# A third of the query/key restacking copies issued by ScalarE instead of the sync engine

## The diff under test

For each chunk, the four copies of row group 0 (queries high with keys high) are issued by ScalarE, right after its own copy of the high part and a wait for that copy's completion. The other eight stay on the sync engine, behind VectorE's low part. The semaphores count the same totals as before.

```diff
+        def move_rows(eng, c, j, r):
+
+            h = PER * c + j
+            a, step = ((0, 2), (0, 3), (1, 1))[r]
+            src = qk_part[HD * j:HD * (j + 1), c % 2, a:a + step + 1:step, :]
+            eng.dma_start(r32(stack[HD * r:HD * (r + 1), :, h, :]), r32(src)).then_inc(stacked[h // 2], 16)
...
                         sp.wait_ge(qk_lo, at(ta, HC, c + 1))
-                        part = qk_part[:, c % 2, :, :]
                         for j in range(PER):
-                            src = part[HD * j:HD * (j + 1), :, :]
-                            h = PER * c + j
-                            for r, (a, step) in enumerate(((0, 2), (0, 3), (1, 1))):
-                                sp.dma_start(r32(stack[HD * r:HD * (r + 1), :, h, :]),
-                                             r32(src[:, a:a + step + 1:step, :])).then_inc(stacked[h // 2], 16)
+                            for r in (1, 2):
+                                move_rows(sp, c, j, r)
...
                         act.activation(qk_part[:, m % 2, 0:3:2, :],
                                        bank[2 + m][:, :].rearrange("p (a n) -> p a n", a=2),
                                        ACT.Copy).then_inc(qk_hi, 1)
+                        act.wait_ge(qk_hi, at(ta, HC, m + 1))
+                        for j in range(PER):
+                            move_rows(act, m, j, 0)
```

## The computation

```python
def layer0(x, adj):                       # attention
    q = (x @ Wq.T).reshape(b, n, 12, 32)
    k = (x @ Wk.T).reshape(b, n, 12, 32)
    v = (x @ Wv.T + bv).reshape(b, n, 12, 32)
    scores = einsum('bqhd,bkhd->bhqk', q, k) * scale + 2 * adj
    p = softmax(where(any(scores != 0), scores, -inf))
    return einsum('bhqk,bkhd->bqhd', p, v).reshape(b, n, h) @ Wo.T + bo
def layer1(h, adj):                       # graph part, twice
    for l in range(2):
        u = (h @ (h @ W_left[l].T).T  on and above the diagonal,
             h @ (h @ W_right[l].T).T below it) / sqrt(384)
        e = exp(u) * adj
        ctx = e / (e.sum(2) + 1e-10) @ (h @ W_lin[l].T + b_lin[l])
        h = relu(layer_norm(ctx, ln_a[l], ln_b[l]))
    return h
x = layernorm(x + layer0(x, adj))
x = layernorm(x + layer1(x, adj))
```

## Baseline

| what | value |
|---|---|
| median of 3 runs | 2438.82 us (2437.58 to 2442.09) |
| span of the profiled execution | 2438.0 us |
| TensorE matmuls (PE) busy | 2295.3 us, 94% |
| VectorE (DVE) busy | 1713.8 us, 70% |
| ScalarE (ACT) busy | 1483.9 us, 61% |
| chain that ended last | PE 82%, DVE 8%, ACT 4%, issue 4%, SPq 1% |
| `stack<-qk_part` copies | 1152 issues, all by the sync engine, 64.0 KB each, 2.0 us to landing (median) |

### One profiled run, no edit

One profiled execution on the slowest core, in us unless ns is written; L12 is line 12 of the kernel. 1 busy time (PEld: TensorE's weight loads), 2 busy tenths in 40 slices (PEclk: granted clock), 3 DMA queues, 4 the chain that ended last, 5 costly groups with the idle time before them and its releaser, 6 DMA issues.

```text
span 2438.0 us, 53401 instructions
## 1 busy us (share of the span) xinstructions
PE 2295.3 (94%) x16218; PEld 2117.9 (87%) x16218; DVE 1713.8 (70%) x5479; ACT 1483.9 (61%) x4831; POOL 382.5 (16%) x556
## 2 busy tenths in 40 slices
PE   6899999999999999999999999999999999999985
PEld 5788988988988988988988988988988988988985
DVE  5577777677777677777677777677777677777663
ACT  4556665556665556665556765556765556765551
POOL 0011111111111111111111111111111111111111
PEclk8899999999999999999999999999999999999997
DMA  5111222211222211222211222211222211222100
GB/s 167 46 37 39 62 62 62 46 42 37 62 62 62 46 42 37 62 62 62 46 42 36 62 62 62 46 42 36 62 62 62 47 42 36 62 62 62 38 19 14
DMA packets 132682, 128.45 MB, mean 53 GB/s; under 512 B 22052, under 2 KB 132648, under 8 KB 132648
## 3 DMA queue, kind: packets, MB, share of 16 engines
q1 hardware_dynamic: 132648, 128.03, 21.3%
HBM read 39.86 MB, written 12.58 MB: 22 GB/s over the span
## 4 chain that ended last, share of the span: by engine, by line
PE 82%; DVE 8%; ACT 4%; issue 4%; SPq 1%; POOL 1%; DVEq 0%; DMA 0%; ACTq 0%; POOLq 0%
PE bank L421 11%; PE bank L436 9%; PE bank L422 9%; PE bank L423 9%; PE bank L431 8%; PE bank L432 8%; PE bank L552 5%; PE bank L531 4%; PE bank L440 4%; PE bank L548 4%; PE bank L549 3%; PE bank L516 3%; DVE stat_b L990 1%; PE bank L591 1%; PE bank L648 1%
## 5 line engine op out<-in xcount | busy, mean ns | idle before, releaser
L717 ACT ACTIVATE prob<-prob,nmax 128x256 f32<-128x256 f32 x768 | 380.0, 497 | 0.0
L888 DVE CUSTOM_DVE_ANT_0 prob<-bank,adj_in 128x256 f32<-128x256 f32 x768 | 279.2, 420 | 52.6 <-PE bank L531 38.7
L431 PE MATMUL bank<-h_hi,w_hi 128*128 128x256 f32 x1152 | 296.8, 286 | 16.6 <-ACT h_hi L753 15.0
L712 ACT ACTIVATE junk<-prob 128x256 bf16<-128x256 f32 x768 | 309.7, 407 | 4.5 <-DVE nmax L888 2.8
L1072 POOL TENSOR_TENSOR ex<-ex,adjT 128x256 f32<-128x256 f32 x128 | 93.1, 749 | 1311.3 <-ACT ex L792 1311.3
L432 PE MATMUL bank<-h_hi,w_lo 128*128 128x256 f32 x1152 | 290.0, 281 | 0.0
L775 ACT ACTIVATE m_hi<-bank 128x512 fp32r<-128x512 f32 x192 | 113.8, 593 | 264.0 <-PE bank L436 264.0
L911 DVE TENSOR_TENSOR qk_part<-bank,qk_part 128x512 fp32r<-128x512 f32 x384 | 246.5, 683 | 32.2 <-ACT qk_part L728 28.6
L728 ACT ACTIVATE qk_part<-bank 128x512 fp32r<-128x512 f32 x384 | 206.3, 589 | 102.8 <-PE bank L531 101.6
L905 DVE TENSOR_SCALAR prob<-prob,rsum 128x256 f32<-128x256 f32 x768 | 251.0, 390 | 6.8
L431 PEld LDWEIGHTS bank<-h_hi,w_hi 128*128 128x128 f32 x1152 | 217.9, 189 | 24.4 <-ACT h_hi L753 21.1
(11 more groups left out here) (128 smaller groups left out, 6087.8 us busy)
## 6 DMA issues: line engine op xcount, KB each, us to landing
stack<-qk_part SPq DMA_DIRECT2D x1152, 64.0 KB, 2.0
xin<-in_x_dram SPq DMA_DIRECT2D x32, 384.0 KB, 3.8
x<-in_x_dram SPq DMA_DIRECT2D x32, 384.0 KB, 3.5
out_dram<-cz SPq DMA_DIRECT2D x32, 384.0 KB, 2.6
adj_in<-in_adj_dram SPq DMA_DIRECT2D x32, 256.0 KB, 2.7
prob<-in_L_gnn_Wq_dram SPq DMA_DIRECT2D x3, 192.0 KB, 2.5
prob<-in_L_gnn_Wk_dram SPq DMA_DIRECT2D x3, 192.0 KB, 3.7
prob<-in_L_gnn_Wv_dram SPq DMA_DIRECT2D x3, 192.0 KB, 4.3
```

Of the source, the lines that this page charges most:

```text
L431: pe.matmul(o, lh, rh, start=k == 0, stop=False)
L712: act.activation(junk[:, n, :], prob[:, g % 2, h % 2, n, :], ACT.Abs, accum_out=asum[:, h, n:n + 1]).then_inc(s_abs, 1)
L717: act.activation(p, p, ACT.Exp, bias=nmax[:, h, n:n + 1], scale=-1.0, accum_out=esum[:, h, n:n + 1]).then_inc(s_exp, 1)
L888: dve.tensor_tensor_reduce(prob[:, g % 2, i, n, :], bank[h % 2][:, n * N:(n + 1) * N], adj_in[:, n, :], -2.0, 3.0e38, ALU.add, ALU.min, nm ...
```

## On the chip

Change in run time: +5.8%.

| | before | after |
|---|---|---|
| median time | 2438.85 us (4 runs) | 2580.30 us (4 runs, 2578.79 to 2587.20) |
| ratio | 1 | 1.0578, interval 1.0558 to 1.0597 |
| span of the profiled execution | 2438.0 us | 2577.1 us |
| mean granted TensorE clock over the span | 0.986 | 0.958 |

The forecast was 2510 us, 2470 to 2540. The direction was right, the loss twice as large as forecast: 141 us against 71.

A forecast was written before the change was run, and what follows sets the result against it. The prediction took TensorE to bound the kernel (82% of the chain of waits). ScalarE's hold behind chunk 0 adds 31 x 2.3 = 71 us, the first turn's 2 us offset by up to 2 regained: 2438.8 + 71 = 2510 us, range 2470 to 2540.

The forecast's parts named there:

- The copies hold nobody up, so landing earlier gains at most 2 us: Stack copies on the sync engine: score weight loads waited twice, 2.0 us together, so earlier landing returns at most about 2 us.
- An issue holds ScalarE as long as the sync engine, about 0.6 us: ScalarE's sequencer: each copy issue holds it in order, ahead of its next activation, for the sync engine's 597 ns.
- A block is 2.5 us: ScalarE after each query/key chunk: four issues, 2.4 us, plus the wait for its own copy, 2.5 us three times a turn.
- 0.3 us of it is slack, so 2.2 to 2.3 us a turn: Behind chunk 0: cz ends 0.3 us before the transposes start on the chain, leaving 2.2 to 2.3 us lost a turn.
- 31 turns pay it, and the first turn about 2 us, set off against up to 2 us regained: Whole span: 31 turns with chunk and transposes lose 71 us; the first turn's 2 us is offset by up to 2.
- Chunks 1 and 2 are absorbed: ScalarE behind chunks 1 and 2: idle time follows chunk 1; chunk 2 passes on 1.5 us, taken up before l_hi.
- The step that failed: The sum over turns: 31 x 2.3 = 71 us lost, with no term for TensorE's clock.
- If ScalarE hands an issue over in 0.1 us, the time is 2440 us: Strongest opposing case, ScalarE's issues: a block is 0.5 us, slack takes most, time 2440 us; within 0.2% was given 9%.
- The rival that blames the DMA side: Experiments' rival: second queue, contention or copy timing does the harm; dummy activations would stay under 2500 us; no chance given.

## Afterwards

### Why the direction was right and the size was not

The main cause of the measured 141 us: behind the copy of chunk 0, ScalarE issues four DMA copies at 0.62 us each before it writes `cz`, and TensorE's next transposes need the bank that `cz` reads. TensorE therefore idles 2.6 us in each of 30 turns, where its waits for `cz` were 7.9 us in the whole span before and are 86.5 us now. With chunk 0's issues alone on ScalarE the kernel took 2582.9 us, with only those of chunks 1 and 2 there 2442.6 us, and with all twelve kept on ScalarE but placed behind the `h_hi` and `m_hi` copies 2437.4 us. That idle time costs twice: once as itself, and once more because the granted clock of TensorE falls to half for 3.4 or 6.8 us around 26 of the 30 gaps. With TensorE given useless matmuls to run in the gap, the changed kernel took 2525.8 instead of 2580.3 us: of the loss, 86 us are the gap itself and 54.5 us the clock.

- **"The copies hold nobody up, so landing earlier gains at most 2 us": right.** Before, score weight loads waited 2.0 us for a copy in the whole span, afterwards not at all, and no gain can be seen.
- **"An issue holds ScalarE as long as the sync engine, about 0.6 us": right.** It took 618 ns on ScalarE (median) against 597 ns, and the next activation came only behind the fourth. The Trainium skill's page "Perfetto Trace Analysis", section "DMA Instruction — HWDGE (DVE, Sync)", says that the sequencer is free for its next instruction only where the reported interval ends; the trace agrees.
- **"A block is 2.5 us": undersized.** It was 2.87 us: four issues and the gaps between them 2.54, the own wait 0.13, and 0.20 from the end of the last issue to `cz`, for which the forecast had no term. What ScalarE does in these 0.20 us the profile does not show.
- **"0.3 us of it is slack, so 2.2 to 2.3 us a turn": undersized.** The slack was there: before, the transposes came onto the chain 0.32 us after the end of `cz`, afterwards 0.05 us after it, so 0.27 us were taken up. But the four transposes on the chain took 0.67 us instead of 0.45. Before, the first of them had begun at 1270.11 us, behind the last projection matmul, and counted on the chain only from 1270.28; afterwards nothing ran ahead of them. 2.87 - 0.27 + 0.22 = 2.82 us, which is what a turn at full clock lost (75.95 against 73.12 us).
- **"31 turns pay it, and the first turn about 2 us, set off against up to 2 us regained": one turn too many.** 30 turns have a `cz` behind chunk 0 (ScalarE waited for its issues there 30 times); the first turn with transposes has none yet. Up to the first `h_hi` the changed kernel lost 1.5 us in all. The hold cost 30 x 2.82 = 85 us, where the forecast had 71.
- **"Chunks 1 and 2 are absorbed": right.** Moved alone they cost 0.18% (0.08% to 0.28%), and a turn in the steady state lasted 73.12 us as before. Chunk 2's block was to pass 1.5 us on; it passed on 1.73 us, of which 0.54 were left at the first `l_hi` copy and nothing at the second.
- **The step that failed: the sum took idle TensorE time at its own length, and the matmuls after it at the speed they had before.** Before, the granted clock stood at 1.00 in a turn, and the forecast carried that over without a term for it. Afterwards 25 of 30 turns lasted 76.5 to 78.5 us instead of 75.95, with a stretch at half clock, in which one 128x256 matmul started 0.21 us after the other instead of 0.12. That is 52 us in the profiled execution and 54 us between the medians with and without the filling, and it alone carries the time out of the range. The Trainium skill's page "TensorE: Matmul & The Clock Gate", section "What's actually happening", has the throttled clock of 1.2 GHz as the default that activity lifts to 2.4. Both levels are in the trace, and the fall comes in the idle gap or within 2 us behind it. The Trainium skill's page "TensorE: Matmul & The Clock Gate", section "HAM oscillation — how this bites in real kernels", prices a throttled stretch at half its length. For the long stretches here, 6.8 us at half clock, that price gives an estimate of 3.4 us; 2.5 us were measured (78.48 against 75.95 us), so the trace is below it. In such a stretch TensorE also waits 0.26 us for `h_hi`, and a matmul's 0.21 us is less than twice 0.12.
- **"If ScalarE hands an issue over in 0.1 us, the time is 2440 us": fell**, as an issue took 618 ns. The forecast's own terms give 31 x (0.5 - 0.3) = 6 us for that case, so about 2445 us.

The rival that blames the DMA side is out as well: with every copy left on the sync engine and ScalarE held by four dummy activations in the same place (2.62 us, 3.54 us from the copy to `cz`), the kernel took 2600.8 us. The Trainium skill's page "DMA: Bandwidth & Descriptors", section "Issuing engines are not separate DMA queues", says that issuing from several engines saves only the sequencer's time for the issue. Here that time was not what limited anything on the sync engine, and it was handed to an engine that had work waiting behind it.

### What to carry to other kernels

Here a DMA issue on ScalarE was an instruction of 0.6 us in that engine's stream. Put such an issue where the trace shows the engine idle, and not simply where its data becomes ready. Look at what stands next in that engine's order, and whose wait it ends; the same twelve issues cost 141 us in one place and nothing a few instructions later. And when a change opens a gap in a nearly full TensorE, add a second term for the clock: here 2.6 us of idle time cost 2.8 us by itself and 1.7 us more on average by the clock.

### What was not expected of the hardware

- A gap of 2.62 us was enough to bring the granted clock from 1.00 to half, though TensorE was busy in 93% of each turn. Behind 18 of 30 gaps the clock was at half before the gap had ended, and the six transposes took 1.54 us instead of 0.87. In 7 it fell one to two microseconds after the gap, when TensorE had done the transposes, had waited another 0.47 us and was busy again. With the gap cut to 0.22 us and the 0.47 us left, the two turns shown had the clock at 1.00, and no turn was longer than 76.0 us.
- The same gap does not always cost the same: of 30 turns, 5 lasted as at full clock, 16 lost 2.3 to 2.5 us and 9 lost less. The order is not random. Turns of 76.5, 77.4, 75.9, 77.8 and 78.3 us followed each other twice in the changed kernel and twice with chunk 0's issues alone on ScalarE. With a hold 0.17 us longer (3.54 against 3.37 us from the copy to `cz`) 29 turns of 30 lasted 78.1 to 78.5 us. What decides between them stays open.
- More work made the kernel faster: 20 useless matmuls in each of 30 turns gained 54.5 us against the changed kernel.
